# A wait for the last gather at the end of every turn, and addresses ahead of waits

### Which function is being tuned?

```python
for l in range(3):                      # first stage group, then x = layernorm(x + h)
    agg = segment_sum(h[src], dst)
    z = (1.0 + eps[l]) * h + agg
    h = relu(z @ W1[l] + b1[l]) @ W2[l] + b2[l]
...
hi, hj = h[src], h[dst]                 # then x = layernorm(x + out)
e = leaky_relu(concat(hi, hj) @ w) @ a
att = exp(e) / segment_sum(exp(e), src)[src]
out = segment_sum(hi * att, dst)
```

### Which lines change?

GpSimd waits at the end of each turn, in all four passes, until the gather into slot 15 has landed, and `stand_alone` puts a semaphore increment behind the wait. On VectorE the address of an add is computed (`lower_ap`) ahead of its waits. In the last stage the windows are loaded once per turn of 16 tiles, VectorE looks at `rows_used` once per four tiles where it did once per two, and in `weights_of` the copy to rel_2, with its two waits, stands ahead of the look-ups' use.

```diff
--- before.py
+++ after.py
@@ -617,6 +617,8 @@
                 with pool.Fori(0, TURNS) as i:
                     for h in range(2):
                         gather_half(no, i, h, table, wide)
+                    pool.wait_ge(row_in[TPI - 1], gathers(no, i))
+                    stand_alone(pool)
 
             gather_rows(0, x, D)
 
@@ -1201,23 +1203,30 @@
                                   rel_t[:, ds(first, QUAD)].rearrange("p (t o) -> p t o", o=1).to_broadcast([P, QUAD, P]),
                                   ALU.is_equal).then_inc(hot_ready, 1)
 
+            def sums_of(window):
+
+                to = agg[:, ds(window * D, D)]
+                dve.lower_ap(to)
+                return to
+
             def add_tile(t, window, sums, summed):
 
+                to = sums_of(window)
                 if summed:
                     dve.wait_ge(rows_used, USED + LAYER_B * T + t + summed)
                 dve.wait_ge(bank_free, HALF + t)
-                to = agg[:, ds(window * D, D)]
                 dve.tensor_tensor(to, to, sums, ALU.add).then_inc(bank_free, 1)
 
             def add_quad(l, group, q, windows):
 
-                dve.wait_ge(rows_used, USED + l * T + group * HALF + (q + 1) * QUAD)
                 for j in range(q * QUAD, (q + 1) * QUAD):
+                    to = sums_of(windows[j])
+                    if j % QUAD == 0:
+                        dve.wait_ge(rows_used, USED + l * T + group * HALF + (q + 1) * QUAD)
                     if j:
                         dve.wait_ge(added[j - 1], l * GROUPS + group + 2)
                     else:
                         dve.wait_ge(added[HALF - 1], l * GROUPS + group + 1)
-                    to = agg[:, ds(windows[j] * D, D)]
                     dve.tensor_tensor(to, to, ps[j][:, 0:D], ALU.add).then_inc(added[j], 1)
 
             def layer_sums(l):
@@ -1422,26 +1431,30 @@
 
             def weights_of(s, group, lap, more):
 
+                here = slice(s * HALF, (s + 1) * HALF)
+                dve.wait_ge(hot_act, len(HOT_ACT) * (group + 1))
+                dve.wait_ge(hot_pool, len(HOT_POOL) * (group + 1))
+                dve.tensor_copy(rel_2[:, :, here], rel_both[:, :, ds(group * HALF, HALF)])
                 dve.wait_ge(looked_up, group + 1)
                 for j in LOOKED:
                     of = ps[4 + 2 * s + j // QUAD][:, (j % QUAD) * HI:(j % QUAD + 1) * HI]
                     ins = dve.scalar_tensor_tensor(chosen[:, j, :], iota_f[:, 0:HI], hi_t[:, ds(group * HALF + j, 1)], of,
                                                    ALU.is_equal, ALU.mult, accum_out=rden_e[:, s * HALF + j:s * HALF + j + 1])
                 own.add(ins)
+                given = exp_both[:, :, ds(TPI + group * HALF, HALF)]
+                dve.lower_ap(given)
                 own.wait()
-
-                dve.wait_ge(hot_act, len(HOT_ACT) * (group + 1))
-                dve.wait_ge(hot_pool, len(HOT_POOL) * (group + 1))
-                here = slice(s * HALF, (s + 1) * HALF)
-                dve.tensor_copy(rel_2[:, :, here], rel_both[:, :, ds(group * HALF, HALF)])
                 dve.tensor_tensor(weight_2[:, :, here], rden_e[:, here].rearrange("p (o t) -> p o t", o=1).to_broadcast([P, 2, HALF]),
-                                  exp_both[:, :, ds(TPI + group * HALF, HALF)], ALU.mult).then_inc(weight_ready, 1)
-
-            def add_half(turn, h):
+                                  given, ALU.mult).then_inc(weight_ready, 1)
+
+            def add_half(turn, h, windows):
                 group = 2 * turn + h
-                windows = load_windows(group * HALF, DVE_E)
                 for j in range(HALF):
-                    add_tile(group * HALF + j, windows[j], ps[j // 2][:, (j % 2) * D:(j % 2 + 1) * D], 2 - 2 * (j % 2))
+                    add_tile(group * HALF + j, windows[h * HALF + j], ps[j // 2][:, (j % 2) * D:(j % 2 + 1) * D],
+                             0 if j % QUAD else QUAD)
+
+            def turn_windows(turn):
+                return load_windows(turn * TPI, DVE_E, TPI)
 
             hot_lo(0, 0, 0)
             hot_lo(1, 1, 0)
@@ -1452,16 +1465,20 @@
                 for h in range(2):
                     weights_of(1 - h, 2 * i + h + 1, i + h, True)
                     hot_lo(1 - h, 2 * i + h + 3, i + 1 + h)
-                    add_half(i, h)
+                    if h == 0:
+                        windows = turn_windows(i)
+                    add_half(i, h, windows)
                 own.leave(TURNS - 2)
             weights_of(1, GROUPS - 3, TURNS - 2, True)
             hot_lo(1, GROUPS - 1, TURNS - 1)
-            add_half(TURNS - 2, 0)
+            windows = turn_windows(TURNS - 2)
+            add_half(TURNS - 2, 0, windows)
             weights_of(0, GROUPS - 2, TURNS - 1, False)
-            add_half(TURNS - 2, 1)
+            add_half(TURNS - 2, 1, windows)
             weights_of(1, GROUPS - 1, TURNS - 1, False)
-            add_half(TURNS - 1, 0)
-            add_half(TURNS - 1, 1)
+            windows = turn_windows(TURNS - 1)
+            add_half(TURNS - 1, 0, windows)
+            add_half(TURNS - 1, 1, windows)
             dve.wait_ge(bank_free, HALF + T)
 
             for k in range(BLOCKS + 1):
```

### What does the profiler show before the change?

One profiled execution on the slowest core, in us unless ns is written; L12 is line 12 of the kernel. 1 busy time (PEld: TensorE's weight loads), 2 busy tenths in 40 slices (PEclk: granted clock), 3 DMA queues, 4 the chain that ended last, 5 costly groups with the idle time before them and its releaser, 6 DMA issues.

```text
span 10348.9 us, 139844 instructions
## 1 busy us (share of the span) xinstructions
PE 6787.9 (66%) x29613; PEld 5106.1 (49%) x29614; DVE 5056.9 (49%) x16299; ACT 1338.8 (13%) x4061; POOL 7186.2 (69%) x7578
## 2 busy tenths in 40 slices
PE   4666666666666666666666666777777777666765
PEld 3444444444434444444444443666666666666664
DVE  3333333333333333433333333766676766777777
ACT  0000000010000000000000000222222222344445
POOL 6777777757777777577777777577777777444443
PEclk6555555565555555555555555888888888777777
DMA  3222222222222222222222222566666666433333
GB/s 85 53 53 53 53 53 53 53 64 53 53 53 53 53 53 53 69 53 53 53 53 53 53 53 51 163 173 173 171 172 172 174 172 172 111 112 112 112 111 110
DMA packets 935452, 929.28 MB, mean 90 GB/s; under 512 B 254994, under 2 KB 745243, under 8 KB 935382
## 3 DMA queue, kind: packets, MB, share of 16 engines
q0 software_dynamic: 240448, 548.24, 20.2%
q1 hardware_dynamic: 629540, 264.34, 9.2%
q10 hardware_dynamic: 65426, 116.27, 4.3%
HBM read 782.72 MB, written 143.75 MB: 90 GB/s over the span
## 4 chain that ended last, share of the span: by engine, by line
POOL 53%; issue 29%; DVE 7%; DMA 5%; DVEq 2%; PE 2%; ACT 1%; POOLq 0%; SPq 0%; ACTq 0%
POOL rows L612 52%; DVE agg L1210 3%; DVE big L1428 2%; DMA idx_now<-src_t 2%; DMA rows<-table_p,idx_now 2%; PE psum L1047 1%; DMA big<-lo_rows 1%; DVEq L383 1%; DVEq L1210 1%; PE psum L929 0%; ACT hot L817 0%; POOLq L617 0%; DVEq L1428 0%; DMA table_g<-work 0%; ACT work L846 0%
## 5 line engine op out<-in xcount | busy, mean ns | idle before, releaser
L916 PE MATMUL psum<-rows,hot 128*128 128x128 f32 x9984 | 3907.6, 495 | 2352.5 <-DMA rows<-table_g,idx_now 1574.3
L916 PEld LDWEIGHTS psum<-rows,hot 128*128 128x128 f32 x9984 | 2504.0, 312 | 3756.0 <-issue 1713.2
L612 POOL DMA_INDIRECT rows<-table_g,idx_now x3328 | 3144.0, 945 | 1140.2 <-issue 1013.3
L1221 DVE TENSOR_TENSOR agg<-agg,psum 128x128 f32 x4992 | 1433.6, 287 | 4058.8 <-PE psum L916 3524.3
L612 POOL DMA_INDIRECT rows<-table_p,idx_now x1664 | 1718.1, 1033 | 518.8 <-issue 482.8
L612 POOL DMA_INDIRECT rows<-in_x,idx_now x1664 | 1574.3, 946 | 507.1 <-issue 506.8
L654 POOL TENSOR_SCALAR hot<-iota_f,big 128x128 f32<-128x128 f32 x832 | 677.8, 824 | 805.0 <-DVE big L1437 805.0
L1017 PE MATMUL psum<-rows,ident 128*128 128x129 f32 x3328 | 847.1, 343 | 545.2 <-DMA rows<-table_p,idx_now 537.5
L1047 PE MATMUL psum<-rows,hot 128*128 128x128 f32 x3328 | 723.1, 380 | 447.7 <-DVE agg L1210 387.4
L1017 PEld LDWEIGHTS psum<-rows,ident 128*128 128x128 f32 x3328 | 626.6, 234 | 676.9 <-issue 391.6
L1047 PEld LDWEIGHTS psum<-rows,hot 128*128 128x128 f32 x3328 | 613.9, 270 | 535.5 <-ACT hot L817 285.7
(11 more groups left out here) (149 smaller groups left out, 4029.5 us busy)
## 6 DMA issues: line engine op xcount, KB each, us to landing
x_of<-rows SPq DMA_DIRECT2D x416, 256.0 KB
rows<-x_of SPq DMA_DIRECT2D x416, 256.0 KB, 3.1
rows<-table_g,idx_now POOLq DMA_INDIRECT x3328, 2.5
work<-rel_rows ACTq DMA_DIRECT2D x208, 256.0 KB, 3.8
big<-lo_rows ACTq DMA_DIRECT2D x208, 256.0 KB, 3.5
rows<-in_x,idx_now POOLq DMA_INDIRECT x1664, 2.5
rows<-table_p,idx_now POOLq DMA_INDIRECT x1664, 3.5
idx_now<-src_t SPq DMA_DIRECT2D x832, 4.0 KB
```

What stands on the lines that cost most here:

```text
L612: pool.indirect_dma_start(out=slots[:, j, 0:wide], out_offset=None, in_=table, in_offset=bass.IndirectOffsetOnAxis(ap=idx_now[:, j:j + 1], ...
L916: ins = pe.matmul(ps[t % HALF][:, 0:D], hot[:, t % HALF, :], row_of(t, D), start=True, stop=True)
L1221: dve.tensor_tensor(to, to, ps[j][:, 0:D], ALU.add).then_inc(added[j], 1)
```

### How fast was the old version?

| what | value |
|---|---|
| median of 3 runs | 10344.39 us (10340.54 to 10352.14) |
| profiled execution, its own time | 10350.58 us |
| its span | 10348.9 us |
| busy PE / DVE / ACT / POOL | 6787.9 / 5056.9 / 1338.8 / 7186.2 us |
| chain that ended last | POOL 53%, issue 29%, DVE 7%, DMA 5% |
| of it line 612 (the gather) | 52% |
| gathers from table_g, idle before each one | 1140.2 us before 3328, of it "issue" 1013.3 us |

### What was expected?

GpSimd was taken to bound the four gather passes and VectorE the last stage: 10,344 + 823 (wait) - 70 (last stage) = 11,097 us. It predicted 11,095 us, 8 times in 10 between 10,950 and 11,230 us.

### Faster or slower?

The edit cost 11.8% of the run time.

The changed kernel takes 11570.84 us (median of 8 runs, 11560.58 to 11588.83), against 10349.5 us for the kernel before: 1.1182 of it, 95% interval 1.117 to 1.1194. The profiled execution has a span of 11567.1 us against 10348.9 us, 1218 us more. The time is above the forecast range, which ended at 11,230 us.

A forecast was written before the change was run, and what follows sets the result against it.

The forecast's parts named there:

- GpSimd bounds the passes, and the wait adds to the end: Four gather passes: GpSimd sets their time, so whatever it waits, once per 16 gathers, lengthens the kernel; together +823 us.
- The landing of the last gather: End of each turn: the next gather waits for landing, 2.5 us after start in layer passes, 3.5 us in table_p's.
- 0.5 us from landing to the next start: End of each turn: semaphore to next gather, estimated as the 0.31 us gap plus some for the loop's branch and waits.
- a layer turn: Layer passes: each turn of 16 gathers gains 2.5 + 0.5 - 1.25 = 1.75 us, 546 us for 312 turns.
- A turn of the table_p pass: Last gather pass: each turn gains 3.5 + 0.5 - 1.34 = 2.66 us, 277 us together.
- VectorE's part in the layer passes: Layer passes: nothing else comes near GpSimd there, so the forecast sum had no term for VectorE's change.
- The last stage: VectorE ring after the gather passes: about half of the address saving comes through, 0.35 us x 208 = 70 us less.
- The earlier address: Last stage: each add pays 0.06 + 0.05 us behind its wait; moved ahead, 0.5 to 0.8 us of a group could go.
- the loads of the windows: Last stage: these loads only move; no time was put down for them.
- the lo_rows transfer: Last stage: it lands 3.62 us behind ScalarE's work, just as VectorE wants it, so only about half the saving comes through.
- The way to the other side: Between gathers: a drained queue cuts gaps to 0.1 us, saving some 1,400 us, about 9,700 us; faster by over 0.2%: 4%.

### Why the direction was right and the size wrong

The kernel became 1221 us slower in the measured times, and the cause of most of it is the wait: added alone to the kernel before, it cost 1109 us (ratio 1.1068, 1.1046 to 1.109). After every 16 gathers GpSimd's queue runs empty, and the next gather cannot start until the last one has landed and the engine has started anew: 2.5 us a turn more in a layer pass. GpSimd bounds all four passes, so all of it shows. The rest is VectorE's part, which cost 111 us net when made alone (1.0107, 1.009 to 1.0123): 262 us lost in the layer passes, 143 us won in the last stage. The changed kernel's stages differ from the kernel before by +1034 us (layer passes), +320 us (table_p pass) and -137 us (last stage).

- **GpSimd bounds the passes, and the wait adds to the end: right.** The idle time ahead of gathers rose by 1077 us. The same wait, put on a gather that had landed by then, changed nothing (10362.15 us against 10361.87 us), so it is the emptied queue that costs, not the instructions.
- **The landing of the last gather, 2.5 us after its start in a layer pass and 3.5 us in the table_p pass: right for the first, high for the second,** where the median fell to 3.1 us.
- **0.5 us from landing to the next start: this term was mis-sized, and it failed.** It is 1.16 us: 0.43 us for the semaphore, the branch and the waits, then 0.73 us until the gather starts. The forecast took the 0.31 us gap between queued gathers as the start-up time of a gather. The two figures would fit if part of the start-up ran while the gather ahead is still being worked on, but no run shows that directly. The kernel before had the true price at the start of a pass: 0.74 us of issue between the landing of the indices and the first gather. With the wait alone, a layer turn gained 2.52 us where 1.75 us was forecast, which over 312 turns is 240 us; the 0.66 us of this term are most of it. A turn of the table_p pass gained 3.24 us where 2.66 us was forecast, 60 us over 104 turns: 0.66 us more from this term, about 0.5 us less from the landing, and about 0.4 us more in the other gathers of the turn, which became slower (1053 ns in the mean against 1033, 535 over 1.0 us against 476). Why more of them are long there stays open.
- **VectorE's part in the layer passes: put at nothing, and wrong, 262 us.** The prediction counted the earlier address in the last stage alone, as nothing comes near GpSimd in the layer passes. But there it shortens four adds from 1.57 to 1.25 us, and so the one-hot operation that follows them starts 0.2 to 0.45 us ahead of a gather, mostly, instead of just after its start. The gather then takes 1.06 to 1.30 us instead of 0.94 us, four times a turn. With the layers' adds put back and all else changed, the kernel took 11313.76 us, 257 us less, and gathers were back at 944 ns in the mean. So the faster adds are shown to be the cause. The page before had a sign of it: its gathers from table_p took 1033 ns, not 945, and of the 626 that started while VectorE worked on two tiles of SBUF (128x392 and more) 435 took over 1.0 us, but none of the 614 that started while it was idle. The GPSIMD Engine Reference of the Trainium skill, section 1 (Specifications), says that GpSimd's SBUF interfaces are shared with VectorE and contended by VectorE instructions with two SBUF inputs. The one-hot operation has two, and the held gathers agree with it: 1233 of the 1235 gathers that started while it ran took over 1.0 us. The adds read one operand from SBUF and one from PSUM, and of the 1061 gathers that started while an add ran none did.
- **The last stage: the mechanism right, the gain twice the 70 us forecast, 137 us.** The earlier address took 0.11 us off each of eight adds, 0.88 us of a group at most, where 0.5 to 0.8 us was put down, and the loads of the windows, thought only to move, are gone from every second group; what each of the two gave was not separated. As forecast, the lo_rows transfer took back part: VectorE waited 83.5 us for it over the stage, 0.4 us a group, where it had waited 5.3 us. In a stretch of the trace two groups take 12.92 us (10800.63 to 10813.55), against 14.03 us before (9409.14 to 9423.17).
- **The way to the other side, that a drained queue would shorten the 0.30 us gaps: it did not occur.** The gaps between gathers inside a turn are still 0.30 us.

The sum with the measured terms: 10,349 + 787 (the wait, layers) + 337 (the wait, table_p) + 262 (held gathers) - 137 = 11,598 us, within 0.3% of the measured 11,571 us. The terms come from kernels that had one part each; the whole change took 27 us less than their sum.

What stays open is what in VectorE's work holds a gather beyond the one-hot operation. Two kernels had VectorE's part alone and a fill with zeros (in SBUF, then in PSUM) ahead of each one-hot operation, to delay it past the gather's start. Both were expected to free the gathers (about 10,210 and 10,220 us, from 10473.09 us without a fill) and instead took 10986.85 us and 10872.9 us: most gathers that started after the fill had begun (989 of 1158 and 958 of 1163) were held until the one-hot operation behind the fill was over, and ended 0.81 us after it. The operation queued behind does not do this by itself: in the kernel before, 1114 gathers started 0 to 0.23 us ahead of a one-hot operation that stood right behind a running add, and none took over 0.96 us. So the fill has a part in it, though it reads nothing from SBUF; how, and whether a fill alone would hold a gather, the runs don't show.

### What carries over to other kernels?

Price a drain of an engine that issues transfers at the whole way from start to start: landing, the exposed loop and wait instructions, and the start-up of a first, unqueued instruction, which is to be read where the engine starts after a wait (0.74 us here), not from the gap between queued ones (0.30 us). When a change makes an idle engine faster, ask which of its operations will then start ahead of an operation on the engine that bounds the stage, and whether the one holds the other; the same instruction with a longer mean in another pass (1033 against 945 ns here) is a sign to follow up. A small shift of a periodic pattern can hit every period: 0.3 us on VectorE cost 262 us on GpSimd.

### What did the runs show of the hardware?

- A gather from GpSimd that follows another one starts 0.30 us after that one's end; one that follows a wait starts 0.73 us after the last instruction ahead of it, at a turn's end in each of the three kernels whose queue was emptied, and 0.74 us at the start of a pass before the change.
- A gather that starts while VectorE's one-hot operation (two SBUF inputs, 128x512 f32, 0.68 us) runs is held until that operation is over: 1.10 us long when the operation started 0.40 us ahead, 1.20 us for 0.30 us, 1.30 us for 0.20 us. When the operation started 0.05 us or more after the gather, the gather kept 0.94 to 0.99 us.
- With a fill of 0.48 us in SBUF or 0.38 us in PSUM just ahead of that operation, gathers of 1.77 and 1.68 us were seen, which had started during the fill: the two operations act as one long hold. Four adds (0.29 us each, one operand in PSUM) just ahead of it do not: gathers that started during them kept 0.94 to 0.96 us.
